# Two moves around TensorE's waits in a two-layer gated cross-attention kernel: unread matmuls at the first stack, and a later load of one expert matrix

**Profile.** The page is one execution under the profiler, slowest core; times in us unless marked ns, Lnnn a source line. Parts: engine busy times, 40 slices in busy tenths (PEclk is TensorE's granted clock), DMA queues, the critical chain, the costliest instruction groups (busy, mean ns, idle before and its releaser), DMA issues.

```text
span 910.9 us, 22474 instructions
## 1 busy us (share of the span) xinstructions
PE 874.7 (96%) x8583; PEld 637.3 (70%) x8583; DVE 629.8 (69%) x1626; ACT 448.8 (49%) x943; POOL 86.7 (10%) x73
## 2 busy tenths in 40 slices
PE   6899999999999999999999999999999999979997
PEld 5567666767668988988898866666666676546554
DVE  4778888878872443233333577888788887569997
ACT  3357666757554221111121337666666665566664
POOL 1011110010100000000000100100100100023332
PEclk9899999999998999999999999999999999989999
DMA  6786777767666434444443457467655454000001
GB/s 158 138 186 148 160 162 153 150 145 158 147 167 172 168 134 161 153 139 143 169 152 110 80 112 144 85 122 162 144 113 111 85 104 84 2 1 0 19 19 36
DMA packets 106712, 109.22 MB, mean 120 GB/s; under 512 B 22735, under 2 KB 98059, under 8 KB 106507
## 3 DMA queue, kind: packets, MB, share of 16 engines
q1 hardware_dynamic: 103291, 105.84, 48.8%
q10 hardware_dynamic: 3316, 1.95, 0.8%
HBM read 60.32 MB, written 1.64 MB: 68 GB/s over the span
## 4 chain that ended last, share of the span: by engine, by line
PE 75%; DVE 14%; issue 5%; DMA 3%; ACT 2%; SPq 0%; POOL 0%; DVEq 0%; ACTq 0%
PE st_ps L977 12%; PE rows_ps L883 9%; PE o_ps L914 8%; PE st_ps L899 7%; PE st_ps L962 6%; PE rows_ps L962 6%; PE st_ps L767 5%; PE st_ps L771 4%; DVE rowmax L1353 3%; PE o_ps L825 3%; PE a_ps L833 3%; DMA stack<-mT 2%; PE a_ps L866 2%; PE a_ps L837 2%; DVE expert_w L1625 2%
## 5 line engine op out<-in xcount | busy, mean ns | idle before, releaser
L1353 DVE TENSOR_REDUCE rowmax<-rows_ps 100x1 f32<-100x361 f32 x512 | 247.6, 525 | 46.6 <-PE rows_ps L883 46.3
L576 ACT ACTIVATE probs<-st_ps 128x400 f32<-128x400 f32 (+1 forms) x384 | 165.1, 511 | 101.5 <-PE st_ps L899 101.1
L883 PE MATMUL rows_ps<-stack 96*128 96x361 bf16 x512 | 129.5, 324 | 6.1 <-DMA stack<-parts 3.5
L493 POOL TENSOR_TENSOR parts<-krest,parts 128x722 bf16<-128x722 f32 x32 | 48.7, 1522 | 708.7 <-ACT parts L549 509.9
L977 PE MATMUL st_ps<-expert_w,stack 128*100 x512 | 116.0, 379 | 0.0
L899 PE MATMUL st_ps<-stack 99*128 99x100 bf16 x1536 | 96.0, 210 | 5.7 <-DMA stack<-mT 3.9
L899 PEld LDWEIGHTS st_ps<-stack 99*128 99x128 bf16 x1536 | 83.2, 99 | 24.4 <-ACT probs L576 6.4
L977 PEld LDWEIGHTS st_ps<-expert_w,stack 128*100 128x100 f32 x512 | 83.0, 167 | 22.5 <-issue 0.5
L649 ACT ACTIVATE stack<-stack 128x800 f32<-128x800 f32 x32 | 27.9, 871 | 143.1 <-DVE stack L1422 143.1
L883 PEld LDWEIGHTS rows_ps<-stack 96*128 96x128 bf16 x512 | 41.7, 99 | 78.0 <-issue 39.6
L914 PE MATMUL o_ps<-probs,v 128*32 128x100 f32 (+1 forms) x3072 | 90.3, 254 | 0.0
(11 more groups left out here) (174 smaller groups left out, 1326.1 us busy)
## 6 DMA issues: line engine op xcount, KB each, us to landing
stack<-parts SPq DMA_DIRECT2D x256, 172.9 KB, 4.5
stack<-in_e_w SPq DMA_DIRECT2D x21, 1024.0 KB, 5.0
parts<-in_e_w SPq DMA_DIRECT2D x11, 1024.0 KB, 5.2
expert_w<-in_e_w SPq DMA_DIRECT2D x16, 512.0 KB, 4.2
context<-in_ctx SPq DMA_DIRECT2D x32, 192.0 KB, 3.6
context<-in_ctx SPq DMA_DIRECT2D x32, 78.8 KB, 3.0
context<-in_ctx SPq DMA_DIRECT2D x32, 64.0 KB, 2.4
expert_w<-in_f_w SPq DMA_DIRECT2D x2, 1024.0 KB, 7.0
```

Source lines behind the costliest of these rows:

```text
L493: pool.tensor_tensor(parts[n % 2][:, 5, :, S:SW], krest[:], parts[n % 2][:, 3, :, S:SW], ALU.subtract)\
L576: act.activation(probs[c % P_BUFS][0:rows, kt, :], st_ps[0:rows, kt, 0:CHUNK * S], ACT.Exp, scale=SCALE).then_inc(exp_done, 1)
L883: pe.matmul(rows_ps[:, j, 0:SC], stack[r][0:SROWS, of_head(h, 0, 128)], stack[r][0:SROWS, of_head(h, S, SC)], start=True, stop=True).then_ ...
L1353: dve.tensor_reduce(rowmax[:, h:h + 1], rows_ps[0:S, j, 0:SC], AX.X, ALU.max)\
```

**Starting point.**

| what | value |
|---|---|
| median time of three runs | 912.9 us (912.41 to 913.03) |
| the profiled execution's own time | 912.83 us |
| its span | 910.9 us |
| TensorE busy | 874.7 us, 96% |
| VectorE busy | 629.8 us, 69% |
| ScalarE busy | 448.8 us, 49% |
| granted clock of TensorE over the span | 0.986 |
| granted clock, 25 to 30 / 30 to 35 / 35 to 40 us | 0.90 / 0.50 / 0.92 |
| granted clock, 270 to 275 / 275 to 278 / 278 to 280 / 285 to 288 us | 1.00 / 1.00 / 0.55 / 1.00 |
| last maxima of layer 0 (`stack<-mT` at 272.64), from issue to use | 5.28 us |
| six exponentials from 278.42 | 2.47 us |

**Reference program.**

```python
x = x + tanh(g_xattn[0]) * L0_xattn(layernorm(x), ctx, mask, Wq, Wkv)   # 16 heads of 16
x = x + tanh(g_ffn[0])   * L0_ffn(layernorm(x), ...)                    # 8 experts, each batch takes 2
x = x + tanh(g_xattn[1]) * L1_xattn(layernorm(x), ctx, ...)             # with biases and w_o
x = x + tanh(g_ffn[1])   * L1_ffn(layernorm(x), ...)                    # 1024 wide, fixed point

# inside an attention, per batch:
attn = softmax(q @ k.T * scale)          # the row maximum is subtracted first
out  = attn @ v
# inside L0_ffn, per batch b, for its two best experts e:
y = gelu(h @ w1[e] + b1[e]) @ w2[e] + b2[e]
```

**Change tried.** On SyncE, the load of the second choice's first matrix, `load_w1(1)`, also waits until the rows of maxima of layer 0's last batch are in their stack; what stands behind it in the queue (weights of layer 1, then the other matrices) comes after it as before. On TensorE, the step for b = -1 is taken out of the loop, and behind it eleven unread matmuls are run, once the third key parts of batch 0 are made.

```diff
@@ -432,6 +432,7 @@
                     sp.wait_ge(stacked[(B - 1) % RING][half], filled(B - 1, half))
                 load_w1(0)
                 sp.wait_ge(st_made, EXP * (B - 1))
+                sp.wait_ge(m_in[(B - 1) % RING], 16 * ((B - 1) // RING + 1))
                 load_w1(1)
                 sp.wait_ge(q_ps, B)
                 sp.wait_ge(k_ps, 2 * B)
@@ -1147,7 +1148,10 @@
                 pe.transpose(st_ps[:, 2, 0:E * FT], eb1_rows, ident[0:E * FT, 0:E * FT])
                 keep_busy(rows_ps[:, 0, 0:C], 6)
                 pe.transpose(st_ps[:, 2, E * FT:E * FT + FT], fb1_rows, ident[0:FT, 0:FT]).then_inc(biases_turned, 1)
-                for b in range(-1, B + 1):
+                step(0, -1)
+                pe.wait_ge(k3_made, 1)
+                keep_busy(rows_ps[:, 0, 0:C], 11)
+                for b in range(B + 1):
                     step(0, b)
                 pe.wait_ge(at_in[0], 16)
                 pe.wait_ge(w2_in, 16 * TOP * E)
```

**Forecast.** TensorE was taken to bound both places, start and middle. The sum was 912.9 - 1.1 (start) - 4.3 (middle) = 907.5 us, with 905.6 to 910.4 us as the range.

**After the run.** Run time stayed within half a per cent, down by 0.31%.

| | before | changed |
|---|---|---|
| median of 21 executions | 913.03 us | 910.73 us |
| lowest, highest | 911.77, 918.2 us | 907.5, 914.71 us |
| ratio (95% interval) | | 0.9969 (0.9955 to 0.9984) |

The change gains 0.31%, 2.8 us by the ratio, about half of the 5.4 us forecast. The executions of the changed kernel fall into two groups: ten lie at 907.5 to 909.69 us, seven at 913.34 to 914.71, four between. The profiled one took 914.0 us, so it belongs to the upper group, and its span of 912.1 us is longer than the 910.9 of before. The granted clock over the span, which every execution has, goes with the groups: 0.992 to 0.996 in the lower ten, 0.988 to 0.992 in the upper seven. The profile shows what the upper group loses, and beside it that both parts do what they were made for.

The account below looks back on a forecast made before the run.

Parts of the forecast that it names:

- Start: 1.1 us gained: First stack and query projection: unread matmuls keep TensorE's clock, scores start 1.7 us late, projection ends 1.1 us earlier.
- Middle: 4.3 us earlier: Layer 0's last maxima: they go alone, the rest of the step runs at full clock, ending 4.3 us earlier.
- The later matrices move along ... so the gain stays: Behind the moved load: later matrices shift too, the next stage is TensorE without gaps, so the 4.3 us stay.
- The way to the other side: Clock falls at the start, losing 1.7 us; second matrix lands 1 us after 286.5: 915.6 us; chance of slower 0.03.
- the rivals: In the follow-up runs: mainly that the clock in later stretches makes the spread or upper group; no chance given.

Follow-up runs that it names:

- the start part alone: The changed kernel with the second choice's matrix loaded as before, only the unread matmuls kept: median 912.24 us, ratio 0.9989 to the kernel before.
- the middle part alone: The changed kernel without the unread matmuls, only the later load of the second choice's matrix kept: median 910.5 us, ratio 0.9976 to the kernel before.

**Why the prediction was right in direction and half in size.**

**The main cause of what was measured.** In about half of its executions the changed kernel runs into a collision one step ahead of the place that was changed. The first choice's matrix (1 MB) and the rows of maxima of batch 14 (9.4 KB) are asked for within 0.3 us of each other on two queues. Where the maxima come late, they take 5.54 us to their use, TensorE waits 1.84 us, its granted clock falls to the lower level (0.59 in the mean of 265 to 270 us, 0.73 in the next 5 us), and that step takes 17.54 us instead of 12.71, 4.8 us more. The run that shows it is the changed kernel with the matrix made to wait for the maxima: six executions took 907.48 to 909.83 us, median 908.81 (ratio to before 0.9931, 0.9907 to 0.9955), against 910.73 for the change as it was made (0.9969), which has ten of 21 executions below 910 and seven above 913. The other way round, with the matrix issued by ScalarE in its own queue ahead of the maxima, ten executions took 912.5 to 916.99 us, median 914.51 (ratio 1.0003): late maxima in every execution take the whole gain, though this arrangement costs about 1 us more than the collision itself (18.52 us for the step against 17.54). Two profiles of upper executions of the changed kernel both have the wait. That "about half" collide is read from the times of the groups, not from traces of each execution. And executions of 916 us and more, which the changed kernel had when it was run again, and up to 919.94 us with the later load of the second matrix alone, lie further above 908 than 4.8 us; what they hold besides is open.

**The collision is not all of the shortfall.** The kernel before seems to have it as well: with the matrix later, its executions from 914 up to 919 us were gone, and its median fell from 914.03 to 912.51 us. With that load later in both kernels, on one chip, the change took the median from 912.51 (twelve executions) to 908.81 us (six), a gain of 3.7 us, where 5.4 were forecast and 2.8 measured; their two ratios to the kernel before (0.9982 and 0.9931) give 4.7 us. So some 0.9 to 1.9 us of the missing 2.6 go with the collision. The rest has two candidates, told below: a middle part that is worth 4.2 us only where the clock falls, and a wait of 1.49 us for the third matrix. No run parts them, and with six executions 3.7 us is not firmly told from either 2.8 or 5.4.

**"Start: 1.1 us gained."** Right, somewhat small. The unread matmuls at the first stack were forecast to begin at 24.1 us and take 5.24; they began at 24.56 and took 5.02. The first scores were forecast at 31.1 and came at 31.00, so close in part by luck: the late begin was made up by the shorter run and by value projections that took 1.59 us instead of 1.76. The clock in 30 to 35 us is 1.00 instead of 0.50. The projection ended 1.4 us earlier (34.63 instead of 36.03). The stack transfers did not hold the gain back: it stands where TensorE turns the maxima of batch 0 from columns into rows (1.39 us) and where it turns those of batch 14 (1.04 us). Over all profiles the turn of batch 0 came at 46.3 to 47.2 us in the three kernels without the unread matmuls and at 44.6 to 45.6 in the five with them. The times don't resolve this part: with the unread matmuls alone the median was 912.24 us of twelve, ratio 0.9989 (0.9968 to 1.001). The Trainium skill, in "TensorE: Matmul & The Clock Gate", section "What's actually happening", says that activity is what releases a clock that is throttled by default; by that rule matmuls whose results nobody reads keep the clock as well as others, and the trace agrees, with 1.00 from 25 to 35 us.

**"Middle: 4.3 us earlier."** The second choice's matrix is asked for behind layer 0's last maxima, so that these come at once and the clock holds. Right for the pair of profiles: 4.19 us (14.42 to 10.23 from the turn of the last maxima to the second choice's product). The maxima alone took 2.49 us from issue, as forecast. But the step took one profile's half clock for the rule; in this term, mis-sized for the other executions, the forecast was too high. In two profiles in which the second matrix was loaded as before, TensorE waited 1.44 and 1.34 us and the clock stayed at 1.00; the stretch took 11.84 and 11.75 us. There the later load is worth 1.5 to 1.6 us. Without the unread matmuls, it gave a median of 910.5 us of twelve executions, ratio 0.9976 (0.9949 to 1.0003). How often before falls into which case was not measured.

**"The later matrices move along ... so the gain stays."** This step, that nothing behind or beside the moved load takes the gain back, missed twice. The first miss is the main cause above: the forecast looked for collisions of the transfers that the change moves, and not at one that it leaves where it is, next to a transfer on another queue, with 0.39 us between the two issues in the trace of before. The second is small: in the profile of the changed kernel with the first matrix later, the third matrix, queued behind the second and the ten weight loads, took 8.69 us to its use and let TensorE wait 1.49 us. With the later load of the second matrix alone, in the same order, it was used 6.26 us after its issue and TensorE didn't wait, so the wait is not shown to follow from the change. Whether the changed kernel's own executions of the lower group have that wait, no profile shows.

**The way to the other side.** The forecast saw it in a clock that falls at the start and a second matrix that comes after 286.5 us. Neither came: the clock held, and the product of the second choice started at 286.12 us without a wait. The loss came by the transfer ahead of it.

**What the rivals claimed.** That the groups are made by the clock in later stretches is refuted as the main cause: with the matrix behind the maxima the median was 908.81 us, with it ahead 914.51 (on another chip, the kernel before at 914.03 on both), and the executions of the two kernels don't overlap; about 1 us of the 5.7 between them belongs to the way the second was made. Later stretches do add 1 to 3 us of spread: from the second choice's product to the first turn of the maxima in layer 1 the eight profiles took 253.0 to 256.0 us, with granted clocks of 0.50 to 1.00 at 525 to 530 us. That the start part brings the collision about is not shown. With the start part alone four of twelve executions lay 914.87 us or higher, with the middle part alone four of twelve at 914.25 or higher; the frequency in each kernel stays open.

**What to carry to other kernels.**

When a large transfer is put behind a small one that the critical path needs, look at every other large transfer that is asked for close to such a small one (here within half a microsecond), also on another queue: the trace of before shows the pair and its margin (0.39 us here), and one semaphore wait settles it (median 908.81 us and a range of 2.4 us over six executions, against 910.73 and 7.2 over 21). Make the same repair in the kernel before when the gain of a change is judged, as it may gain too (914.03 to 912.51 us here). A kernel whose executions fall into groups should be compared by its groups: one profile stands for one group, and its span can even be longer (912.1 against 910.9 us) where the median is shorter. Filling a known wait of TensorE with unread matmuls can pay when the next work would otherwise run at half clock, even if they delay that work: in the pair of profiles 1.6 us of delay at the first scores had become a lead of 1.39 us by the first turn of the maxima, too little to show in the median by itself.

**What the runs showed of the hardware that was not expected.**

- A transfer of 9.4 KB whose use came 2.49 us after its issue when it ran alone took 5.54 us beside a 1 MB load on another engine's queue that had been issued 0.11 us ahead, and TensorE didn't wait for it where the load was issued 0.39 to 0.51 us behind it; with the load 0.29 us behind, it waited 2.20 us. The matrix took 6.2 us to land, so the maxima came 0.5 us ahead of its end. The Trainium skill, in "DMA: Bandwidth & Descriptors", section "Queues, rings and completion order", says that each of the 16 engines goes round between its queues packet by packet. By that rule the small transfer should slip in between parts of the large one; this trace doesn't show it slip in early, and the measurement decides.
- The issue of the small transfer takes longer (0.76 us) than that of the large one (0.40 us), and in the five profiles where the two stand on different queues the one whose issue ended first came without delay, by margins down to 0.02 us; this was not tested.
- TensorE's clock fell behind waits of 1.84, 2.20 and 3.13 us for the maxima of batch 14 and of 1.90 us for those of batch 15, and stayed at 1.00 behind waits of 1.34 and 1.44 us for those of batch 15. The fall cost more than the wait ahead of it: 14.42 us against 11.84 over the same work, with waits of 1.90 and 1.44 us, leaves 2.1 us for the fall, and of the 4.83 us lost at batch 14 only 1.84 are wait.
